# Another order for the last tiles' Q, K and V between a recurrence and an attention stage, with buffers of their own

**Profiler page.** The page is one execution under the profiler, slowest core; times in us unless marked ns, Lnnn a source line. Parts: engine busy times, 40 slices in busy tenths (PEclk is TensorE's granted clock), DMA queues, the critical chain, the costliest instruction groups (busy, mean ns, idle before and its releaser), DMA issues.

```text
span 483.0 us, 22590 instructions; the slowest of 8 cores (479.4 to 483.0 us)
## 1 busy us (share of the span) xinstructions
PE 439.9 (91%) x6496; PEld 338.4 (70%) x6496; DVE 423.9 (88%) x2637; ACT 324.3 (67%) x1723; POOL 301.5 (62%) x634
## 2 busy tenths in 40 slices
PE   0498999999999999999999999999999956799995
PEld 0497778777777777677777767776777735467773
DVE  2898999999999999999999999999999904799961
ACT  1457675687878877786878687768767733465641
POOL 2438875367787678867666877777776655032443
PEclk9999999999995555555555555555555579799998
DMA  7980000000020002000200010010002002424541
GB/s 196 327 266 5 3 4 3 18 11 4 4 60 12 3 4 69 3 4 3 70 2 4 17 55 5 2 60 12 4 3 69 3 24 69 150 75 145 141 146 65
DMA packets 10411, 25.60 MB, mean 53 GB/s; under 512 B 1712, under 2 KB 1712, under 8 KB 9904
## 3 DMA queue, kind: packets, MB, share of 16 engines
q1 hardware_dynamic: 9712, 23.60, 15.5%
q10 hardware_dynamic: 576, 0.56, 0.6%
HBM read 15.77 MB, written 8.39 MB: 50 GB/s over the span
## 4 chain that ended last, share of the span: by engine, by line
PE 49%; DVE 24%; issue 11%; ACT 9%; POOL 3%; DMA 2%; ACTq 0%; POOLq 0%; DVEq 0%; SPq 0%
PE psum L544 16%; PE psum L532 15%; DVE psum L1051 6%; PE psum L650 5%; DVE tanh_delta L1074 4%; DVE stage_out L1032 4%; ACT qk_sq L750 4%; PE psum L607 3%; PE psum L459 2%; DVE known L1085 2%; POOL head_rms L1336 2%; PE psum L551 2%; PE psum L496 2%; DMA coup_f<-coup_T 2%; ACT tanh_f L814 1%
## 5 line engine op out<-in xcount | busy, mean ns | idle before, releaser
L544 PE MATMUL psum<-tanh_delta,coup_hi 128*128 128x16 f16 x4096 | 151.3, 175 | 5.0 <-DVE tanh_delta L1074 3.2
L544 PEld LDWEIGHTS psum<-tanh_delta,coup_hi 128*128 128x128 f16 x4096 | 129.6, 104 | 14.7 <-DVE tanh_delta L1074 6.3
L814 ACT ACTIVATE tanh_f<-stage_out 128x32 f32<-128x32 f32 x384 | 73.5, 229 | 67.0 <-DVE stage_out L1032 65.0
L544 PEld LDWEIGHTS psum<-tanh_moved,coup_lo 128*128 128x128 f16 x1000 | 61.2, 126 | 71.7 <-issue 62.7
L1032 DVE TENSOR_TENSOR stage_out<-psum,known 128x32 f32<-128x32 f32 x512 | 86.3, 191 | 6.0 <-PE psum L544 1.7
L1326 POOL TENSOR_TENSOR pd_part<-p_part,drive 128x64 f32<-128x64 f32 x192 | 59.7, 325 | 48.9 <-ACT p_part L800 48.7
L544 PE MATMUL psum<-tanh_moved,coup_lo 128*128 128x16 f16 x1000 | 77.7, 188 | 1.0 <-DVE stage_out L1032 0.4
L532 PE MATMUL psum<-wqkv_lo,xg_hi 128*128 128x512 f32 (+1 forms) x114 | 75.4, 690 | 0.0
L532 PE MATMUL psum<-wqkv_hi,xg_lo 128*128 128x512 f32 (+1 forms) x125 | 73.2, 634 | 0.0
L532 PE MATMUL psum<-wqkv_hi,xg_hi 128*128 128x512 f32 (+1 forms) x132 | 73.0, 619 | 0.0
L1051 DVE SCALAR_TENSOR_TENSOR psum<-stage_out,psum 128x64 f32<-128x64 f32 x320 | 71.4, 223 | 0.8 <-DVE stage_out L1032 0.5
(11 more groups left out here) (147 smaller groups left out, 923.7 us busy)
## 6 DMA issues: line engine op xcount, KB each, us to landing
v_scratch<-v_row SPq DMA_DIRECT2D x16, 256.0 KB
x_all<-v_scratch SPq DMA_DIRECT2D x8, 512.0 KB, 4.0
wqkv_f<-w_qkv SPq DMA_DIRECT2D x1, 3072.0 KB, 25.5
x_all<-x_T SPq DMA_DIRECT2D x4, 512.0 KB, 26.8
wemb_f<-w_emb SPq DMA_DIRECT2D x1, 2048.0 KB, 14.8
x_scratch<-x_row SPq DMA_DIRECT2D x8, 256.0 KB
x_in<-x_scratch SPq DMA_DIRECT2D x8, 256.0 KB, 4.3
out<-wemb_f SPq DMA_DIRECT2D x8, 256.0 KB, 4.2
```

The costliest lines, as they stand in the source:

```text
L544: mm = pe.matmul(ps_chunk(chunk), w[:, k, chunk * P:(chunk + 1) * P], x[:, k, :], start=(anew and k == 0 and chunk % 2 == 0), stop=(k == C ...
L814: act.activation(tanh_of(n)[:, half], stage_in(n)[:, half], ACT.Tanh, scale=to_q[s]).then_inc(tanh_f32_ready, 1)
```

**Old kernel.**

| what | before |
|---|---|
| time, median of 3 (lowest to highest) | 484.2 us (484.1 to 484.21) |
| profiled execution, its own time | 484.49 us |
| its span, slowest core (core 7); all cores | 483.0 us; 479.4 to 483.0 us |
| PE / DVE / ACT / POOL busy | 91% / 88% / 67% / 62% of the span |
| last x1 of the recurrence written (VectorE) | 383.9 us |
| first score product of the attention | 411.9 us |
| mean granted TensorE clock, cores 0 to 7 | 0.68, 0.78, 0.99, 0.68, 0.99, 0.68, 0.99, 0.73 |

**Task.**

```python
# x: (128, 64, 512), cond: (128, 512); heads 16, d 32
def derivative(q, p, drive):
    return (q - q**3 / 3 - p + drive + tanh(q) @ coupling.T + bias,
            0.08 * (q + 0.7 - 0.8 * p))
# 64 steps of RK4 (4 stages each), q and p clipped to +-20; q is kept after each step
x1 = x + q_trace
scale, shift = split(cond @ W_emb + b_emb)          # per batch row
xn = rms_norm(x1, g_norm) * (1 + scale) + shift
q, k, v = split_heads(xn @ W_qkv)
q, k = rms_norm(q, g_q), rms_norm(k, g_k)           # per head, over d = 32
o = softmax(q @ k.T * d**-0.5) @ v                  # over the 64 steps
return x1 + o + o @ W_out
```

**Modification.** TensorE leaves the background loop after four slots behind the recurrence, takes two thirds of tile 7's K (eight products), the sum of squares, the last third, and only then the rest of tile 6's V. Tile 6's K rows are turned behind tile 7's Q, into a bank of their own. Tile 6's K gets one square over the whole row on ScalarE, one sum on VectorE, one root over 16 heads on GpSimd and one norm on VectorE, in place of single heads on ScalarE and two halves on GpSimd. Tile 7's rows go to `qk_last` and `v_last`, which lie where `probs` and `PT` are written later, and its row scale to `rms_last`. `v_last` is zeroed by GpSimd in slot 234 of the recurrence.

```diff
+        rms_last = sb("rms_last", [P, 1])
...
+        qk_last = staged_emb[:, 4 * N:6 * N]
+        v_last = staged_emb[:, 0:2 * N].rearrange("p (e n) -> p e n", e=2)
...
+        def rows_of(tile):
+
+            return (qk_last, v_last) if tile == LAST else (qk_row, v_row)
...
-        GAINS_AT, DIAG_ZERO_AT = [54, 55], [[177, 181, 185, 189], [209, 213, 217, 221]]
+        GAINS_AT, DIAG_ZERO_AT, V_ZERO_AT = [54, 55], [[177, 181, 185, 189], [209, 213, 217, 221]], 234
...
                 for e in range(2):
-                    sp.dma_start(v_scratch[:, e, steps, :].rearrange("b t n -> t b n"), v_row[:, e, :]).then_inc(v_stored, 16)
+                    sp.dma_start(v_scratch[:, e, steps, :].rearrange("b t n -> t b n"), rows_of(tile)[1][:, e, :]).then_inc(v_stored, 16)
...
-                        if tile >= 0 and i in slots:
+                        if tile >= 0 and i in slots and not (tile == LAST - 1 and part):
...
-                    mm = pe.transpose(bank[:, g * P:(g + 1) * P], qk_row[:, part * N + g * P:part * N + (g + 1) * P], ident[:, :])
+                    mm = pe.transpose(bank[:, g * P:(g + 1) * P], rows_of(tile)[0][:, part * N + g * P:part * N + (g + 1) * P], ident[:, :])
...
                             pe.wait_ge(v_scaled, 2 * tile)
-                            pe.wait_ge(KT_ready, 2 * tile)
+                            if tile < LAST:
+                                pe.wait_ge(KT_ready, 2 * tile)
...
-            for slot in range(INST, INST + LASTS):
+            for slot in range(INST, INST + 4):
                 background(slot)
-
-            project(LAST + 1, 2 * PRODUCTS, 2 * (PRODUCTS + C))
+            project(LAST + 1, 2 * PRODUCTS, 2 * (PRODUCTS + 2 * C))
             pe.wait_ge(x1_row_ready, 2 * LAST)
             pe.wait_ge(x1_sq_summed, 1)
             pe.matmul(ps_sumsq[LAST], x1_sq_sum[:, :], ones[:, 0:1], start=True, stop=True).then_inc(sumsq_ready, 1)
-            project(LAST + 1, 2 * (PRODUCTS + C), 4 * PRODUCTS)
+            project(LAST + 1, 2 * (PRODUCTS + 2 * C), 4 * PRODUCTS)
+            for slot in range(INST + 4, INST + LASTS):
+                background(slot)
             project(LAST + 1, 0, 2 * PRODUCTS)
             turn(LAST, range(C))
+            pe.wait_ge(input_ready, 2 * INST + 2)
+            turn_qk(LAST - 1, 1, range(G), psum[:, 0, :])
             project(LAST + 1, 4 * PRODUCTS, 6 * PRODUCTS)
             turn_qk(LAST, 1, range(G), ps_qkv[1])
             turn_qk(LAST, 0, range(G // 2), ps_qkv[0])
-            pe.wait_ge(KT_ready, 2 * TILES)
-            turn_qk(LAST, 0, range(G // 2, G), ps_qkv[1])
+            pe.wait_ge(x1_ready, T)
+            turn_qk(LAST, 0, range(G // 2, G), psum[:, 1, :])
...
             act.activation(x1_sq[:, :, :], x1_flat(LAST), ACT.Square).then_inc(x1_sq_ready, C)
             for c in range(C):
                 split_xg(LAST, c, 1)
-            for slot in range(INST, INST + LASTS):
-                background(slot)
+            def square_row(tile, part):
+
+                act.wait_ge(qk_row_ready, 4 * tile + (4 if tile < LAST else 4 - 2 * part))
+                act.activation(qk_sq[:, :, :].rearrange("p k n -> p (k n)"), rows_of(tile)[0][:, part * N:(part + 1) * N],
+                               ACT.Square).then_inc(qk_sq_ready, 1)
+
+            act.wait_ge(qk_sum_ready, 2 * HEADS * LAST - HEADS)
+            square_row(LAST - 1, 1)
+            keep_qk(LAST - 1, 0, ps_qkv[0], range(2))
             act.wait_ge(qk_sum_ready, 2 * HEADS * LAST)
-            for k, part in enumerate((1, 0)):
-                if k:
-                    act.wait_ge(qk_sum_ready, 2 * HEADS * LAST + HEADS)
-                act.wait_ge(qk_row_ready, 4 * LAST + 2 * k + 2)
-                act.activation(qk_sq[:, :, :].rearrange("p k n -> p (k n)"), qk_row[:, part * N:(part + 1) * N],
-                               ACT.Square).then_inc(qk_sq_ready, 1)
+            square_row(LAST, 1)
+            for e in range(2):
+                keep_v(LAST - 1, e)
+            act.wait_ge(qk_sum_ready, 2 * HEADS * LAST + HEADS)
+            square_row(LAST, 0)
+            keep_qk(LAST - 1, 1, psum[:, 0, :], range(2))
             for half in range(2):
                 copy_x1_row(LAST, slice(half * PIECE, (half + 1) * PIECE), 1)
             keep_qk(LAST, 1, ps_qkv[1], range(2))
...
             def copy_PT(i):
+                if i == 0:
+                    act.wait_ge(v_stored, 32 * TILES)
                 act.wait_ge(PT_ready, i + 1)
                 act.activation(PT_flat, ps_PT, ACT.Copy).then_inc(PT_copied, 1)
...
+            def sum_row(tile, part, k):
+
+                heads = slice(part * HEADS, (part + 1) * HEADS)
+                dve.wait_ge(head_eps_ready, 4 * tile if tile == LAST else 4 * (tile - 1) + 4)
+                dve.wait_ge(qk_sq_ready, k)
+                dve.tensor_reduce(head_sum[:, heads], qk_sq[:, :, :].rearrange("p k (h d) -> p (k h) d", d=D), AX.X, ALU.add).then_inc(qk_sum_ready, HEADS)
...
-                dve.wait_ge(x1_sq_ready, C)
-                dve.tensor_reduce(x1_sq_sum[:, :], x1_sq[:, :, :].rearrange("p c n -> p n c"), AX.X, ALU.add).then_inc(x1_sq_summed, 1)
                 for c in range(C):
                     dve.wait_ge(xg_hi_ready, C * TILES + c + 1)
                     dve.tensor_tensor(xg_lo[TILES % 2][:, c, :], xg[:, c, :], xg_hi[TILES % 2][:, c, :].bitcast(F32),
                                       ALU.subtract).then_inc(xg_lo_ready, 1)
+                dve.wait_ge(x1_sq_ready, C)
+                dve.tensor_reduce(x1_sq_sum[:, :], x1_sq[:, :, :].rearrange("p c n -> p n c"), AX.X, ALU.add).then_inc(x1_sq_summed, 1)
+
             def last_tile():
 
+                sum_row(LAST - 1, 1, 1)
                 mean_square(LAST)
                 dve.wait_ge(rms_col_ready, TILES)
                 dve.wait_ge(shift_rows_ready, 6)
-                dve.wait_ge(qk_turned, 4 * LAST)
-                for k, part in enumerate((1, 0)):
+                def scale_row(part):
+
-                    heads = slice(part * HEADS, (part + 1) * HEADS)
-                    dve.wait_ge(qkv_done, 3 * TILES + k + 1)
-                    stt(qk_row[:, cols], ps_qkv[part], rms_col[:, 0:1], shift_rows[:, cols], ALU.mult, ALU.add).then_inc(qk_row_ready, 2)
-                    dve.wait_ge(head_eps_ready, 4 * LAST)
-                    dve.wait_ge(qk_sq_ready, k + 1)
-                    dve.tensor_reduce(head_sum[:, heads], qk_sq[:, :, :].rearrange("p k (h d) -> p (k h) d", d=D), AX.X, ALU.add).then_inc(qk_sum_ready, HEADS)
-                norm_heads(1)
+                    dve.wait_ge(qkv_done, 3 * TILES + 2 - part)
+                    stt(qk_last[:, cols], ps_qkv[part], rms_last[:, 0:1], shift_rows[:, cols], ALU.mult, ALU.add).then_inc(qk_row_ready, 2)
+
+                scale_row(1)
+                sum_row(LAST, 1, 2)
+                norm_heads(LAST - 1, 1)
+                scale_row(0)
+                sum_row(LAST, 0, 3)
+                norm_heads(LAST, 1)
                 for e in range(2):
                     dve.wait_ge(qkv_done, 3 * TILES + 3)
-                    dve.wait_ge(v_stored, 32 * LAST)
-                    stt(one_in_two(v_row[:, e, :], e), one_in_two(ps_qkv[2], e), rms_col[:, 0:1],
+                    dve.wait_ge(zeros_ready, 2 + 2 * G)
+                    dve.wait_ge(v_row_ready, 2 * LAST)
+                    stt(one_in_two(v_last[:, e, :], e), one_in_two(ps_qkv[2], e), rms_last[:, 0:1],
                         one_in_two(shift_rows[:, 2 * N:3 * N], e), ALU.mult, ALU.add).then_inc(v_row_ready, 1)
                 spread_KT(0)
-                norm_heads(0)
-
+                norm_heads(LAST, 0)
                 dve.wait_ge(qk_turned, 4 * TILES)
                 dve.wait_ge(gqk_ready, 1)
                 for g in range(G // 2, G):
                     o = dve.tensor_scalar(QT_parts[1][:, g - G // 2, :, LAST * TT:T],
-                                          ps_qkv[1][:, g * P:(g + 1) * P].rearrange("p (t b) -> p b t", b=B),
+                                          psum[:, 1, g * P:(g + 1) * P].rearrange("p (t b) -> p b t", b=B),
                                           gqk_col[:, 0:1], None, ALU.mult)
                 o.then_inc(QT_ready, 1)
 
...
-                else:
+                elif tile < LAST:
                     pool.wait_ge(v_scaled, 2 * tile)
                 pool.wait_ge(mean_ready, tile + 1)
-                pool.tensor_tensor(rms_col[:, :], mean_sq[:, :], minus_half[:, :], ALU.pow).then_inc(rms_col_ready, 1)
+                pool.tensor_tensor((rms_last if tile == LAST else rms_col)[:, :], mean_sq[:, :], minus_half[:, :], ALU.pow).then_inc(rms_col_ready, 1)
...
+                if slot == V_ZERO_AT:
+                    pool.memset(v_last, 0.0).then_inc(zeros_ready, 1)
...
-            for slot in range(INST, INST + LASTS):
+            for slot in range(INST, INST + 4):
                 background(slot)
             root(LAST)
+            head_roots(4 * LAST - 2, HEADS, HEADS, 2)
```

(30 more changed lines are left out.)

**Predicted.** A chain of dependent steps sets the attention's start, with GpSimd the limit after the change: 484.2 - 7.9 (Q's root earlier) + 0.4 (zeroing) gives 476.7 us, range 474.9 to 479.3 us.

**Outcome.** Change in run time: -1.4%.

| | before | after |
|---|---|---|
| time, median of 4 (lowest to highest) | 484.2 us (484.1 to 484.53) | 477.37 us (476.94 to 478.88) |
| ratio | | 0.9863, 95% interval 0.984 to 0.9886 |
| spans of the 8 cores in the profiled execution | 479.4 to 483.0 us | 473.7 to 477.3 us |
| last x1 to the start of tile 7's row root, mean of 8 cores | 12.57 us | 5.02 us |
| start of the row root to the end of Q's root | 11.97 us | 12.93 us |

In some executions the cores of one die take some 6 to 9 us longer (beside the first four experiments the kernel before had a median of 485.09 us, with several executions near 490 us), so the experiments are judged by these stretches and only then by their ratios.

The account below looks back on a forecast made before the run.

Parts of the forecast that it names:

- the order on TensorE: Behind the recurrence: tile 7's K no longer waits for tile 6's K transposes, only for four slots ending near 385.4.
- The prediction's length: End of the recurrence to Q's root on GpSimd: Q's root ends at 400.8 against 408.70, 7.9 us earlier.
- all 30 products at nearly full clock: TensorE behind the recurrence: 1.09 us per four products of K, tile 6's V and Q; 8.2 us, Q done at 393.6.
- Tile 7's row root: GpSimd behind the recurrence: the first term of its chain, placed near 388.9.
- GpSimd's V additions: GpSimd between tile 6's K root and tile 7's K root: 1.41 us, ending at 393.7.
- its terms: GpSimd's chain: row root 388.9, tile 6's K root 392.3, V additions 393.7, K's root 397.1, Q's root 400.8.
- GpSimd becomes the limit: Ahead of the attention after the change: GpSimd's own chain of roots and V additions sets Q's root's end, 400.8.
- the zeroing in the recurrence: Zeroing of tile 7's V buffer: may cost a few tenths, entered as 0.4 us; 1 us in the slower case.
- The attention behind keeps its length: Everything behind Q's root keeps its length, as tile 7's V and its store move forward with it.
- The wait of the first copy into `PT`: Attention, in the slower case: waiting for tile 7's V store holds it 2 us, part of 485.2 us; slower had chance 0.02.

Follow-up runs that it names:

- the first four experiments: Earliest follow-up runs on the changed kernel, beginning with TensorE's old order (ratio 0.9958), tile 6's K by single heads (0.983), tile 7's V in the old buffer (0.9821).

**Why the prediction was right, and where its terms missed.**

- **The cause of the gain is the order on TensorE.** Tile 7's K products stood behind tile 6's K transposes, which waited for squares, roots and norms on ScalarE and GpSimd; they started 9.8 us behind the last x1 of the recurrence and start 1.6 to 2.0 us behind it now. The prediction said so, and it is shown: with TensorE's old order put back (and the steps of the other engines that hang on it), and the cheaper steps and new buffers kept, Q's root ended 24.01 us behind the last x1, against 24.53 in the kernel before and 17.95 in the changed one. That is 6.06 of 6.58 us. That kernel's ratio to the one before was 0.9958 (0.9896 to 1.002), the changed one's 0.9863 (0.984 to 0.9886).
- **The single square and root of tile 6's K bring little.** With single heads and two roots put back in the new order, the stretch from the row root to the end of Q's root grew by 0.4 us only. The norm on VectorE was not put back by itself.
- **The prediction's length was 1.05 us too short between the last x1 and Q's root** (16.9 us; measured 17.95 as a mean, 18.41 on the slowest core), mainly in two terms. First, it took all 30 products at nearly full clock, from one core's window that averaged 0.89. On the slowest core after the change the granted clock was still 0.50 from 384 to 388 us and rose 3.9 us behind the last x1; the first four K products took 1.91 us and not 1.1. Tile 7's row root thus ended 5.6 us (mean) and not 5.0 us behind the last x1. The one core on which the clock rose about 1 us behind the last x1, with 1.10 us for these four, had the row root's end at 4.7 us and Q's at 17.12 us. Second, it took 1.41 us for GpSimd's V additions, but they overlap VectorE's norm of tile 6's K, and the two hold each other up: 1.87 and 1.15 us together, 1.42 and 0.68 us with one put behind the other. That is 0.46 us more on the chain. The Trainium skill, page "SBUF — State Buffer", section "Who interferes with whom", says that a VectorE instruction with two SBUF inputs contends with a GpSimd instruction that reads SBUF; the traces agree, with 0.46 us more on either side. Two smaller slips nearly cancel. The prediction had no term for the 0.17 us that GpSimd waits ahead of the V additions, and its terms add up to 400.7 (388.9 + 3.4 + 1.41 + 3.4 + 3.6), where it wrote 400.8.
- **"GpSimd becomes the limit" was only half the truth.** With the sum of squares taken behind four products in place of eight, the row root came 0.94 us earlier and the end of Q's root stayed at 17.95 us; with K's row scale freed of the wait for tile 6's V products as well it came to 16.91 us. These are means; cores with the same time for the first four K products show it too (1.75 us: 18.17 against 18.15 us with the first edit; 1.91 us: 17.22 and 17.30 against 18.41 us with both). TensorE's 18 products of K and V, by way of K's row scale, its square and the V copy, tie with GpSimd's roots within 0.17 us, the idle time ahead of the V addition. The prediction's sum went along GpSimd alone and lost only these 0.17 us by it, as the other chain is no longer than that.
- **What the prediction called small was small.** It set a few tenths for the zeroing in the recurrence, and the step takes 0.34 us more on each core. The attention behind keeps its length (70.93 and 71.03 us). The wait of the first copy into `PT` for the V stores did not delay it: ScalarE stands idle for 1.63 us ahead of that copy before and after the change, and each time for TensorE's products. With tile 7's V in the old buffer, and without the zeroing, the way to the first score product was 0.5 us longer and the recurrence 0.34 us shorter.
- **The time.** The mean of the eight spans fell from 481.0 to 474.9 us, 6.1 us: 6.65 up to the first score product, less 0.47 for a recurrence that ends later (0.34 of it the zeroing) and 0.1 in the attention. The median time, which is that of the slowest core, fell by 6.83 us; 7.5 was forecast, and 477.37 us lies inside the range of 474.9 to 479.3 us. That the two come so close is in part luck. The stretches give 6.1 us, 1.4 us less than the forecast: the 1.05 us above; 0.24 us because the chain before was read on one core (Q's root ended 24.77 us behind its last x1, the mean is 24.53 us); and the small terms. The 0.7 us by which the median fell further than the mean span have no cause that the runs show; in the two profiled executions the slowest core's span fell by 5.7 us (483.0 to 477.3 us).

**What to carry to other kernels.**

When an in-order engine idles ahead of a long block of products because a short step of older work is queued first, look for the products whose operands are ready and put the short step behind them; what it needs is a place of its own for the new rows. Then sum up the other engines again in the new order: work that had lain in a gap (here tile 6's root and V addition) moves into the chain and takes part of the gain back (0.96 of 7.55 us). When two chains tie, shortening one shows nothing; a single trial without effect does not say that the chain was not a limit. Where the clock rises at a different moment on every core, compare cores of the same pace and not only means.

**What was not expected of the hardware.**

The granted clock is not always borne out by the products. On core 7 of the changed kernel it reads 1.00 in every window from 380 to 390 us, but the timeline of TensorE there and the window beside it (its us, TensorE's busy us, granted clock, DMA share, GB/s) show:

```profile
381.25 1.20 PE L540 MATMUL psum<-wqkv_hi,xg_hi 128*128 128x512 f32 x2
...
383.53 1.61 PE L540 MATMUL psum<-wqkv_hi,xg_hi 128*128 128x512 f32 x4
384.98 1.10 PE L540 MATMUL psum<-wqkv_lo,xg_hi 128*128 128x512 f32 x4
```

```profile
382.00:384.00 2.00, 2.00 (x8) 1.00 0.00 0
```

Two products in 1.20 us are what core 0 takes at a granted clock of 0.50, four in 1.61 us lie between its 1.91 us at 0.50 and 1.10 us at full clock, and the four from 384.98 on, 3.4 us behind the last x1, take 1.10 us. So the pace rose only within the four products from 383.53 on, between 2.0 and 3.4 us behind the last x1, which ended at 381.56. How soon the pace rose differed between cores, and with it the start of the row root, from 4.18 to 5.48 us behind the last x1. From the row root on all eight cores took 12.92 to 12.94 us to the end of Q's root.

The second is the size of the mutual delay of VectorE and GpSimd: where the norm (0.68 us by itself) and the additions (1.42 us) coincide, each side takes some 0.46 us longer.
